# x_proj of a Mamba layer contracted once, with its 33 outputs on partitions

### Which function is being tuned?

```python
x_inner, res = jnp.split(xr, 2, axis=-1)
x_inner = jax.nn.silu(x_inner)
for c in range(2):
    x_inner = jax.nn.silu(_causal_dwconv(x_inner, conv_w[l, c], conv_b[l, c]))
proj = jnp.einsum('bsd,pd->bsp', x_inner, x_proj_w[l])     # 512 -> 33
dt_raw, Bm, Cm = (proj[..., :1], proj[..., 1:1 + N], proj[..., 1 + N:])   # N = 16
dt = jax.nn.softplus(dt_raw * dt_proj_w[l][:, 0] + dt_proj_b[l])
def step(h, inp_t):
    dt_t, x_t, B_t, C_t = inp_t
    h = h + dt_t[..., None] * (h * A + x_t[..., None] * B_t[:, None, :])
    y = jnp.einsum('bdn,bn->bd', h, C_t)
    return (h, y)
```

### Which lines change?

x_proj is contracted once (`projt`), with its 33 outputs on partitions and the 384 tokens of the unit as columns; ScalarE copies it to `pr_t`. The token form (`projn`) is made from `pr_t` by three transposes, and the repeated C (`crep`) by one product of `pr_t` with a 0/1 matrix `c_rep`, made once. The repeated copy of the weights, which GpSimd made once a layer, is gone. `projt` is put at -6.47 in the order, `projn` stays at -6.07.

```diff
@@ -83,7 +83,7 @@
 
 PRE_AT = {"hist": (-14.56,), "inx": (-12.2, -11.85, -11.03, -10.64), "conv0": (-11.88, -11.66, -10.81, -10.28),
           "csilu0": (-11.06, -10.73, -10.04, -9.41), "conv1": (-9.68, -9.56, -9.39, -8.43),
-          "csilu1": (-9.28, -7.45, -7.35, -7.12), "ing": (-10.33, -9.62, -8.95, -7.49), "gone": (-4.43,), "projn": (-6.07,),
+          "csilu1": (-9.28, -7.45, -7.35, -7.12), "ing": (-10.33, -9.62, -8.95, -7.49), "gone": (-4.43,), "projt": (-6.47,), "projn": (-6.07,),
           "crep": (-5.25,), "brep": (-4.71,), "zed": (-6.26,), "cb": (-6.26,), "lu": (-4.69,), "sabs": (-5.25,),
           "sexp": (-4.92,), "sln": (-4.77,), "dt": (-4.7,), "proda": (-4.6,), "storea": (-4.8,),
           "xnat": (-4.63, -4.43, -4.17), "prodb": (-3.82,), "iadd": (-2.53,), "storeb": (-4.34,), "storei": (-3.21,),
...
@@ -193,7 +193,7 @@
 
 
 ORDER = order()
-IN_BANK = ("emb", "rowst", "hid", "xturn", "inx", "ing", "projn", "crep", "brep", "xnat", "yturn", "outp",
+IN_BANK = ("emb", "rowst", "hid", "xturn", "inx", "ing", "projt", "projn", "crep", "brep", "xnat", "yturn", "outp",
            "hxt", "hop1", "hop2", "hqt", "hffn")
 BANK_OF = {item: k for k, item in enumerate(item for item in ORDER if item[0] in IN_BANK)}
 
...
@@ -276,7 +276,8 @@
         xn = sb("xn", [P, 2, HID])
         win_sb = sb("win_sb", [P, KH, 2 * DI])
         wx_sb = sb("wx_sb", [P, KD, XP])
-        wxc_sb = sb("wxc_sb", [P, KD, P])
+        pr_t = sb("pr_t", [XP, UT])
+        c_rep = sb("c_rep", [XP, P])
         pads = sb("pads", [P, 2, KD, HIST + UT])
         prods = sb("prods", [P, CRING, UT])
         xi = sb("xi", [P, KD, UT])
...
@@ -661,14 +654,11 @@
                 pool.wait_ge(rows_in, 16 * (l + 1))
                 nc.gpsimd.tensor_scalar(rows_sb[:, 2, :], rows_sb[:, 2, :], Y_SCALE, None, ALU.mult).then_inc(d_scaled, 1)
 
-            repeat_c(0)
             for item in ORDER:
                 if item[0] == "rows":
                     scale_rows(item[1])
                 elif item[0] == "zed" and item[1:] == (0, 0):
                     scale_rows(0)
-                elif item[0] == "w_x":
-                    repeat_c(item[1])
                 else:
                     item_pool(item)
 
...
@@ -748,6 +738,13 @@
                     acc = pads[:, 1, c, HIST:] if v == 0 else xi[:, c, :]
                     act.wait_ge(added, (TAPS - 1) * (n + 1))
                     nc.scalar.activation(acc, acc, ACT.Silu).then_inc(conv_done, 1)
+                elif kind == "projt":
+                    b = taken(act, item)
+                    u = unit(*item[1:])
+                    if u:
+                        taken(act, ("projn", *divmod(u - 1, UNITS)))
+                        taken(act, ("crep", *divmod(u - 1, UNITS)))
+                    nc.scalar.activation(pr_t[:], dense_ps[0:XP, b, 0:UT], ACT.Copy).then_inc(drained[b], 1)
                 elif kind == "projn":
                     b = taken(act, item)
                     u = unit(*item[1:])
...
@@ -874,24 +871,26 @@
                         mm = nc.tensor.matmul(dense_ps[:, b, 0:UT], win_sb[:, k, o:o + P],
                                               xT[:, k, UT * i:UT * i + UT], start=(k == 0), stop=(k == KH - 1))
                     mm.then_inc(full[b], 1)
-                elif kind == "projn":
+                elif kind == "projt":
                     _, l, i = item
                     b = claim(pe, item)
                     pe.wait_ge(conv_done, n_conv(l, i, 1, KD - 1) + 1)
                     pe.wait_ge(wx_in, 16 * (l + 1))
+                    for k in range(KD):
+                        mm = nc.tensor.matmul(dense_ps[0:XP, b, 0:UT], wx_sb[:, k, :], xi[:, k, :],
+                                              start=(k == 0), stop=(k == KD - 1))
+                    mm.then_inc(full[b], 1)
+                elif kind == "projn":
+                    b = claim(pe, item)
+                    moved(pe, ("projt", *item[1:]))
                     for s in range(3):
-                        for k in range(KD):
-                            mm = nc.tensor.matmul(dense_ps[:, b, XP * s:XP * s + XP], xi[:, k, P * s:P * s + P], wx_sb[:, k, :],
-                                                  start=(k == 0), stop=(k == KD - 1))
+                        mm = nc.tensor.transpose(dense_ps[:, b, XP * s:XP * s + XP], pr_t[:, P * s:P * s + P], ident[0:XP, 0:XP])
                     mm.then_inc(full[b], 1)
                 elif kind == "crep":
                     b = claim(pe, item)
-                    pe.wait_ge(wxc_done, item[1] + 1)
-                    pe.wait_ge(conv_done, n_conv(item[1], item[2], 1, KD - 1) + 1)
-                    for k in range(KD):
-                        mm = nc.tensor.matmul(dense_ps[:, b, 0:UT], wxc_sb[:, k, :], xi[:, k, :],
-                                              start=(k == 0), stop=(k == KD - 1))
-                    mm.then_inc(full[b], 1)
+                    moved(pe, ("projt", *item[1:]))
+                    pe.wait_ge(cst_step, 9)
+                    nc.tensor.matmul(dense_ps[:, b, 0:UT], c_rep[:], pr_t[:], start=True, stop=True).then_inc(full[b], 1)
                 elif kind == "brep":
                     b = claim(pe, item)
                     pe.wait_ge(cst_step, 9)
...
@@ -1055,6 +1054,8 @@
             total(m_state, ident.rearrange("p (b n) -> p n b", n=N))
             total(m_cg.rearrange("p (c g) -> p c g", c=UC), ident.rearrange("p (c y g) -> p c g y", c=UC, g=2))
             add(fold, ident[:, 0:64], ident[:, 64:128])
+            nc.vector.tensor_copy(c_rep[:].rearrange("p (b n) -> p b n", n=N),
+                                  ident[0:XP, 1 + N:XP].unsqueeze(1).to_broadcast([XP, 8, N]))
             mul(sq, c_m, c_m)
             times(neg, c_m, -1.0)
             nc.vector.memset(cst_sb[:, K_SEL:K_SEL + 3 * P], 0.0)
```

More of the change, by code:

```diff
@@ L351, in build @@
         patch_in, rowsp_in, rowst_in = sem("patch_in"), sem("rowsp_in"), sem("rowst_in")
-        wxc_done = sem("wxc_done")
         zeroed = sem("zeroed")
@@ L516, in item_sp @@
                     l = item[1]
-                    taken(sp, ("projn", l - 1, UNITS - 1))
-                    taken(sp, ("crep", l - 1, UNITS - 1))
-                    sp.wait_ge(wxc_done, l)
+                    taken(sp, ("projt", l - 1, UNITS - 1))
                     sp.dma_start(wx_sb[:], w_x[l]).then_inc(wx_in, 16)
@@ L576, in _ @@
             nc.gpsimd.tensor_copy(ident16[:], ident)
[L578 to L581, removed]
             def inv_std(mv, r, s, base, eps):
```

### What does the profiler show before the change?

The page is one execution under the profiler, slowest core; times in us unless marked ns, Lnnn a source line. Parts: engine busy times, 40 slices in busy tenths (PEclk is TensorE's granted clock), DMA queues, the critical chain, the costliest instruction groups (busy, mean ns, idle before and its releaser), DMA issues. The chain is left out here.

```text
span 923.1 us, 13070 instructions
## 1 busy us (share of the span) xinstructions
PE 759.9 (82%) x3887; PEld 339.9 (37%) x3887; DVE 696.5 (75%) x1166; ACT 559.5 (61%) x1013; POOL 572.3 (62%) x744
## 2 busy tenths in 40 slices
PE   1998677899889888898898888988988889839973
PEld 0332432433434334334343343343433434313352
DVE  5242662887978968879789688797896888957867
ACT  0047676576786677767866777678667785302132
POOL 0138486487695885876958858769588586402233
PEclk9999966899999999999999999999999999879997
DMA  7100076493784754937847549388475394684101
GB/s 269 40 30 1 17 193 157 93 229 105 179 231 116 164 141 114 234 103 182 229 115 167 138 115 235 100 186 225 115 164 142 88 234 103 149 219 108 37 24 57
DMA packets 59000, 128.05 MB, mean 139 GB/s; under 512 B 9668, under 2 KB 14324, under 8 KB 58420
## 3 DMA queue, kind: packets, MB, share of 16 engines
q1 hardware_dynamic: 58932, 127.23, 54.9%
HBM read 74.48 MB, written 52.72 MB: 138 GB/s over the span
## 5 line engine op out<-in xcount | busy, mean ns | idle before, releaser
L874 PE MATMUL dense_ps<-xT,win_sb 128*128 128x384 f32 x384 | 155.4, 532 | 53.5 <-ACT xT L705 21.8
L743 ACT ACTIVATE prods<-pads,par_sb 128x384 f32<-128x384 f32 x288 | 162.2, 605 | 37.5 <-POOL pads L613 24.7
L613 POOL TENSOR_TENSOR pads<-pads,prods 128x384 f32<-128x384 f32 x144 | 153.4, 1072 | 17.6 <-ACT prods L743 3.4
L613 POOL TENSOR_TENSOR xi<-xi,prods 128x384 f32<-128x384 f32 x144 | 142.9, 1000 | 16.8 <-ACT prods L743 2.7
L1286 DVE SCALAR_TENSOR_TENSOR late<-decay,late 128x1024 f32<-128x1024 f32 x88 | 107.1, 1217 | 15.4 <-PE decay L936 15.0
L874 PEld LDWEIGHTS dense_ps<-xT,win_sb 128*128 128x128 f32 x384 | 69.3, 199 | 133.4 <-issue 45.2
L922 PE MATMUL readout<-late,lq 128*48 128x512 f32 x384 | 107.1, 633 | 12.0 <-DVE late L1276 11.3
L1290 DVE TENSOR_TENSOR late<-inject,late 128x1024 f32<-128x1024 f32 x88 | 107.8, 1225 | 9.5 <-DVE late L1286 0.5
L947 PE MATMUL inject<-late,lu 28*64 28x512 f32 x768 | 107.1, 627 | 4.0 <-DMA late<-xd 2.3
L961 PE MATMUL sums<-late,cst_sb 128*64 128x512 f32 x272 | 97.6, 618 | 2.0 <-DVE late L1276 1.8
L936 PE MATMUL decay<-late,cst_sb 24*64 24x512 f32 x704 | 96.5, 618 | 0.8 <-DVE late L1286 0.8
(11 more groups left out here) (154 smaller groups left out, 1335.7 us busy)
## 6 DMA issues: line engine op xcount, KB each, us to landing
xd<-xs SPq DMA_DIRECT2D x48, 448.0 KB, 7.0
late<-xd SPq DMA_DIRECT2D x96, 224.0 KB
xd<-xs SPq DMA_DIRECT2D x48, 384.0 KB, 6.0
late<-xd SPq DMA_DIRECT2D x88, 192.0 KB
yd<-xs SPq DMA_DIRECT2D x48, 192.0 KB, 3.7
late<-yd SPq DMA_DIRECT2D x72, 128.0 KB, 4.2
late<-xd SPq DMA_DIRECT2D x88, 96.0 KB
win_sb<-w_in SPq DMA_DIRECT2D x4, 1024.0 KB, 7.2
```

The source lines that it names most:

```text
L613: nc.gpsimd.tensor_tensor(acc, acc, by_time(prods[:, m % CRING, :]), ALU.add).then_inc(added, 1)
L743: nc.scalar.activation(prods[:, m % CRING, :], pads[:, v, c, SEQS * k:SEQS * k + UT], ACT.Copy, scale=par_sb[:, l % 2, w + k:w + k + 1]).t ...
L874: mm = nc.tensor.matmul(dense_ps[:, b, 0:UT], win_sb[:, k, o:o + P], xT[:, k, UT * i:UT * i + UT], start=(k == 0), stop=(k == KH - 1))
```

### How fast was the old version?

| | before |
|---|---|
| median of 3 runs | 925.23 us (924.74 to 926.82) |
| profiled execution | 924.92 us, span 923.1 us |
| PE busy | 759.9 us (82%) |
| DVE busy | 696.5 us (75%) |
| ACT busy | 559.5 us (61%) |
| POOL busy | 572.3 us (62%) |

### What happened to the run time?

Change in run time: +3.5%.

The changed kernel takes 959.69 us (957.83 to 960.19, 4 runs); the kernel before, run beside it, takes 926.03 us (924.74 to 930.92, 4 runs). The ratio is 1.035, with a 95% interval of 1.0309 to 1.0391: slower by about 34 us. The profiled execution took 959.51 us.

The account below looks back on a forecast made before the run. The prediction took the start of VectorE's first product with x_proj as setting each unit's pace, not TensorE. Delays of 1.6 to 3 us in 12 units gave 19 to 36 us, less a third to a half for slack: 942 us, range 926 to 957.

Parts of the forecast that it names:

- The late sums: TensorE: the new product holds it until about 533.2, so the y tile's last sums (1.1 us) end at 534.3.
- The 3 us: VectorE's first product with x_proj, in the unit read: starts near 536.5 instead of 533.5, behind the y tile's four operations.
- The 1.6 us: VectorE's product with x_proj: the predicted delay, about 1.6 us, in units where the convolution is done early.
- that start sets the pace of the unit: VectorE is busy almost without a gap from its first product with x_proj, so that start sets the pace, in 12 units.
- queues with slack further on should take back a third to a half: Queues further on: their slack should take back a third to a half of the 19 to 36 us delay.
- The prediction's own sum without that discount: Delay of VectorE's product with x_proj before slack: 1.6 to 3 us in 12 units, 19 to 36 us.
- The saved work: TensorE's x_proj and the forms made of it: 5.7 us becomes 4.3 a unit, 17 us less over 12 units.
- VectorE's "picked": TensorE's wait between repeated C and repeated B, 21.2 us in 12 times; the saved time was expected to lengthen it.

### Why was the prediction right in direction and wrong in size?

**The main cause.** The change put its new product on TensorE ahead of the y tile's last sums (a y tile is 128 tokens of the scan's output), in 11 of 12 units. Those sums had filled TensorE's wait for the convolution; now they stand behind the product, and, measured from the convolution's last silu, the y tile starts 3.3 to 4.4 us later in eight of these units and 6.0 to 7.4 in two in which the clock had fallen. With the new product moved behind the sums and nothing else changed, the kernel took 932.34 us, against 959.69 us for the change and 923.49 us for the kernel before, run beside it: that is 27 us less, or 24 by the two ratios to the kernel before (1.035 and 1.0096), of 34 us. The same order put into the kernel before, with none of the new arithmetic, took 981.03 us.

**The late sums.** The prediction said that the sums would end late, and VectorE's product with x_proj would start 3 us later in a unit like the one it had read, 1.6 us where the convolution is done early. The 3 us were right: it starts 6.02 us after the last silu in most units, where it was 3.26 to 3.49, and 9.00 us in a unit in which the clock had fallen. The 1.6 us were not found: in ten of the 11 units it starts 2.5 to 5.7 us later, in one 3.6 us earlier, where x_proj had stood behind sums that were late themselves. Over the 11 units that is 28.1 us. VectorE's wait for the sums went from 30.5 to 70.5 us.

**The step that failed: "that start sets the pace of the unit".** The prediction took the start of VectorE's product with x_proj as what sets the pace. It is not the last thing that softplus waits for. With that product put ahead of the y tile's operations on VectorE it started 1.7 us a unit earlier, and the kernel took 979.40 us, 20 us more than the changed kernel. What sets the pace is the start of softplus on ScalarE, and in the changed kernel the other line that the late sums delay gets there last: sums, the y tile's statistics on VectorE, 1/std on GpSimd, the y norm on ScalarE, and, behind that norm in ScalarE's order, the exponential of softplus. From the last silu to that exponential the 11 units took 108.2 us before, 140.3 us in the changed kernel and 158.9 us in the run just named, while the rest of the 11 stretches took 569.3, 572.3 and 572.9. With the first operation of softplus moved ahead of the norm as well, that part was 145.1 us and the kernel took 959.78 us; the exponential was still behind the norm, and a kernel with it ahead was not run. But those last two kernels have the norm at the same place (10.36 and 10.37 us after the last silu in most units), and the one with the earlier exponential is 20 us faster; and the last one has the norm 1.8 us later a unit than the changed kernel and takes the same time. So it is the exponential that the time goes with, and the norm matters by standing ahead of it. In the kernel before, the norm was ready only just ahead of softplus's turn: it started at 535.75 and softplus at 536.47, 0.9 us after VectorE's product was done. The slack seen in that line in that unit was 1.3 us, in which the y statistics waited for GpSimd (over at 531.75, taken up at 533.06): the norm is 2.9 to 3.3 us later in the same eight units. The wrong path cost the forecast little, since the two lines end close together: in the changed kernel VectorE's product is done at 422.11, the norm starts at 422.71, and softplus at 423.43. Over the 11 units the product is 28.1 us later than before and the exponential 32.1.

The Trainium skill, on its page "TensorE: Matmul & The Clock Gate", section "Architectural detail: the array is 16× 32×32, not 1× 128×128", says that ScalarE and VectorE take their queues strictly in order. The trace agrees: with the first operation of softplus moved ahead of the norm, the exponential's table load waited until 427.74, behind the norm, though the exponential's operand was ready at 424.47.

**The size: "queues with slack further on should take back a third to a half".** This is the term that put the number out of reach. They took back nothing. The prediction's own sum without that discount was 19 to 36 us, that is 944 to 961 us, and the measured time of 959.69 is in it, near its upper end. The discount had no row behind it. The traces give the sum step by step: 28.1 us later at VectorE's product, 4.0 more up to the exponential, and from there to the next unit's last silu, where slack should have shown, 3.0 more and nothing less. That is 35.1 us over the 11 units, where the prediction had 17.

**The saved work.** The prediction put it at 17 us of TensorE and expected it to end in the wait for VectorE's "picked", which stands ahead of the repeated B. The work saved is nearly that: x_proj and the two forms made of it took 69.8 us of TensorE before and 53.9 us after. It did end in waits, but in others. The wait for "picked" stayed (20.6 us after 21.2). Instead TensorE waited 32.6 us for the drain of the repeated C's bank ahead of the y turn, and 19.7 us ahead of the new product (4.9 before). Nor did its busy time fall, 758.5 us after 759.9, since other products ran at the lower clock: those for the repeated B alone took 34.7 us and not 19.3.

**The clock, which the prediction did not have.** TensorE's mean granted clock fell from 0.951 to 0.906. The changed kernel in two stretches of a unit, the first of which ends where the products for the repeated B start (columns: stretch, length, busy time of PE, PEld, DVE, ACT, POOL, then PEclk, DMA share, GB/s):

```profile
424.00:429.40 5.40, 1.30 (x5) 0.72 (x5) 5.11 (x14) 5.34 (x5) 0.92 (x2) 0.73 0.82 204
429.40:433.00 3.60, 3.58 (x10) 2.68 (x10) 2.48 (x4) 3.60 (x7) 0.77 (x2) 0.50 0.11 25
```

and the kernel before, again up to the repeated B and behind it:

```profile
478.00:481.90 3.90, 2.35 (x12) 1.56 (x10) 3.70 (x13) 3.87 (x3) 0.90 (x2) 1.00 0.85 213
481.90:485.00 3.10, 2.83 (x14) 1.65 (x14) 2.72 (x4) 3.10 (x7) 1.01 (x3) 1.00 0.45 95
```

Ahead of the repeated B TensorE is now busy 1.30 of 5.40 us, and the products behind run at half clock, 1.2 GHz; before it was busy 2.35 of 3.90 us and stayed at 1.00, 2.4 GHz. The idle time is the wait for the drain of the repeated C's bank: with one product for the repeated C in place of four TensorE is through earlier, and then waits for VectorE.

```profile
427.33 1.12 PE L969 MATMUL dense_ps<-cst_sb,late 128*128 128x128 f32 x4 [3.14 <-DVE lq L1172]
```

The Trainium skill, "TensorE: Matmul & The Clock Gate", section "What's actually happening", says the clock has these two levels and falls to the lower one when TensorE is idle. These windows agree: the fall comes with 3.14 us of idle time. The lower clock was not the main cause: with the lost work issued again for its own sake the changed kernel took 958.86 us, as much as without, though this restored the clock in some units only; and with the order alone put back 27 us came back while the products for the repeated B still took 30.8 us. With the order put back, the same filling took 1.3 us off the median, which the runs don't separate; in the two traces the part behind the exponential is 3.4 us shorter with it.

**What is left.** With the order put back the kernel is still 0.96% slower (0.65 to 1.27%) than before. In the sums over the traces it lies behind the exponential, 8.9 us; with the filling it is 5.6 us. Ahead of the exponential ten units are 4.3 us longer together, and one is 4.1 us shorter. Which part of that is the longer chain to the token form (0.7 to 0.9 us a unit later at VectorE's product with x_proj) and which the clock elsewhere is open.

### What carries over to other kernels?

Where every engine runs one fixed order, a product moved ahead of another one delays all that the second one feeds; follow each of those consumers to the engine where it meets the critical work in a queue, and not only the consumer of the thing that was changed. A wait of an in-order engine that other work fills is not free room: the filler that moves behind the new work is late by at least the length of that work (here 3.3 to 4.4 us in most units, behind a product of 2.7). Discount a delay for slack only by a row that shows the slack; and work saved on an engine that waits afterwards gives no time, and can cost it clock. To tell which of two late things sets the pace, move one and look for two kernels in which the other stays put.

### What did the hardware show that was not expected?

Fewer partitions did not make a matmul shorter. With 33 output partitions and 384 columns the median instruction took 486 ns, and with 128 output partitions, in the kernel before, 486 ns too; the product from 33 input partitions took 482 to 587 ns (median 535), and 482 ns in the median where it was issued four times in a row. Only fewer products saved time. ScalarE's copy of 33 partitions by 384 took 484 ns, about as long as its silu on 128 partitions of that width (512 ns).

The idle time ahead of a product did not by itself tell at which clock the product ran. In two units of the changed kernel the 4.2 and 4.3 us ahead of the new product look alike: TensorE was busy for 1.52 and 1.58 us of them and idle for the last 2.27. In one the product ran at a granted clock of 1.00 and took 2.42 us for its first seven instructions, in the other it ran at 0.50 and took 4.66.

Nor did a fall come only where TensorE was idle. In the kernel before with the order alone changed, TensorE idled 1.48 us ahead of x_proj, was then busy for 2.88 of 3.00 us at a granted clock of 1.00, and the clock was 0.58 in the 4.00 us behind that, in which TensorE was busy all the time. In the changed kernel 1.44 us of idle time stood at the same place, and the clock was 1.00 for the product and the sums.
